# A two-layer vision tower on one core: turning of h before the output, values before the context, gate marks in PSUM, pixels in two transfers

## The chip, the cores and the metric

The kernel runs on one core of a Trainium2 chip. The core has five engines that run side by side and wait for each other by semaphores: TensorE (PE in the profile; its weight loads are PEld), VectorE (DVE), ScalarE (ACT), GpSimd (POOL) and SyncE (SP), which issues most transfers here. The metric is the device time of one execution in microseconds. Most executions of a kernel agree within 0.3%.

## The reference

32 images of 64 x 64 x 3 are cut in patches of 16 x 16, 16 to an image: 512 tokens of 768 numbers. All is in fp32.

```python
h = patches @ W + b + pos_emb                              # 512 tokens x 192
h = layernorm(h + attention(h, Wq, Wk, Wv, Wo))            # 12 heads of 16, an image (16 tokens) at a time
# second layer: 8 experts, the two greatest of each token count
probs = softmax(h @ Wg.T + bg); top_w, top_idx = top_k(probs, 2)
combine = zeros(tokens, 8).at[top_idx].add(top_w)
hw = (h @ A.T + ba) * combine                              # 8 experts x rank 16
qkv = h @ Wqkv.T + bqkv + 2 * (hw @ Bm + combine @ bb)
h = layernorm(h + softmax(q @ k.T / 4) @ v @ Wproj.T + bproj)
```

## The kernel before

The tokens are four tiles of 128 (eight images each). A tile in a layer is a unit: units 0 to 3 are the first layer's tiles, units 4 to 7 the second's, so unit u of the second layer (a gated unit) needs the normalised h of unit u - 4. LAST is 7. The program of each engine is written out by hand, and the order of each engine's work is fixed by it; semaphores carry the data between engines. TensorE's loop over t = 0 to 6 does most of unit t, the context and output of unit t - 1 and the first steps of unit t + 1:

- turn_h(t + 1) (L477) transposes h of the next unit into PSUM (bank T, or G for units 1 and 3). For a gated unit it waits for GpSimd's normed. ScalarE's turned_h (L264) copies it to hT.
- queries_keys (L516) computes, in two parts, the queries and the rest of the keys (bank QK); gate(t + 1) (L541), between the two parts for t = 3 to 6, the adapter's A products and the expert logits in bank G, columns 0 to 135.
- other_images (L559) writes the mask into the scores' banks S: it waits until VectorE has read the last scores.
- context(t - 1) (L586) multiplies the turned probabilities of the unit before with its values, 24 small products, into the low columns of bank CX.
- values(t) (L530) fills bank V; ScalarE's values (L282) copies it out, after the next keys or adapter copies.
- turn_gated(t + 1) (L553) transposes VectorE's hw and comb, into bank G; ScalarE's turned_gated copies both.
- scores(t) (L570) waits for the queries, for VectorE's spread keys kxa and GpSimd's kxb.
- first_keys(t + 1) (L496) writes the first keys to the high columns of CX. It waits for hT, for `cx_ok` of unit t - 1 (VectorE has read the context out of CX) and for a gated unit for the adapter's copies.
- output(t - 1) (L603) waits for the turned context and writes bank Y.

VectorE's loop (L434) does, in this order: residual(t - 2) from bank Y, two_greatest(t + 1) (the marks of the two greatest logits: `zap` and `chosen`), moments(t - 2), weighted(t + 1) (`comb`, `hw`), context(t - 1) (`rden`, `cx`), turned_context(t - 1), softmax_shift(t), spread_keys(t + 1) and turned_probs(t). The marks are all in SBUF. ScalarE's loop (L312) does values(t - 1), exps(t - 1), turned_h(t + 1), keys(t), gate_exps, queries(t), turned_gated(t + 1). GpSimd's does spread_keys(t) (`kxb`) and normed(t - 2) (three instructions, the last writes `h`).

At the start TensorE runs 37 products on a tile of zeros (`idle`), then the 24 embeddings, six chunks of 128 pixels for each of four tiles. A chunk is one transfer of [all tokens of the chunk | its rows of W], 704 columns, the even chunks issued on SP and the odd ones on ScalarE's queue.

## Time and profile before

| | us |
|---|---|
| median of 3 runs | 71.17 (71.03 to 71.39) |
| the profiled execution | 71.45 |
| its span | 69.2 |
| TensorE products busy | 60.9 (88%) |
| TensorE weight loads busy | 52.1 (75%) |
| VectorE busy | 45.1 (65%) |
| ScalarE busy | 27.6 (40%) |
| GpSimd busy | 26.4 (38%) |

The span is the time between the first and the last instruction that the trace shows; the execution's own time is 2.25 us longer. Products of TensorE overlap, so that a busy row is longer than the distance from its start to the next one's start; distances of starts are what adds up.

### The profile page before, as it was taken

How to read it: one execution, taken by the hardware profiler on the slowest of the kernel's cores; microseconds unless marked ns; L12 is line 12 of the kernel's file. 1: busy time of each engine (PE TensorE's matmuls, PEld its weight loads, DVE VectorE, ACT ScalarE, POOL GpSimd, SP SyncE). 2: the span in 40 equal slices, each digit the busy share in tenths (PEclk: the TensorE clock that was granted, in tenths of full speed). 3: DMA queues.
4: the chain of work that ended last, by engine and by line, in shares of the span. 5: the costliest groups of instructions: out<-in, count | busy, mean ns of one | idle time of the engine just before them, and what ended most of it. 6: DMA issues, size and time to landing. Idle time of an engine off the chain costs nothing.

```text
span 69.2 us, 1891 instructions
## 1 busy us (share of the span) xinstructions
PE 60.9 (88%) x749; PEld 52.1 (75%) x749; DVE 45.1 (65%) x129; ACT 27.6 (40%) x89; POOL 26.4 (38%) x53
## 2 busy tenths in 40 slices
PE   3999999999979999996799969999999999989500
PEld 4999999877757987784499838985998598879400
DVE  3800000541576998969987799689968987896740
ACT  0280000034783765722491519453925484060000
POOL 6995003004114038406800573048206815810440
PEclk9999999999999999999999999999999999999996
DMA  0899999910000000000000000000000010010011
GB/s 0 236 408 413 369 291 310 245 27 0 0 0 0 0 9 0 0 0 0 9 0 0 5 0 5 0 9 0 0 0 0 9 57 0 0 57 9 0 57 57
DMA packets 2586, 4.47 MB, mean 65 GB/s; under 512 B 265, under 2 KB 1481, under 8 KB 2578
## 3 DMA queue, kind: packets, MB, share of 16 engines
q1 hardware_dynamic: 2002, 3.08, 14.8%
q10 hardware_dynamic: 576, 1.28, 5.0%
q8 instruction: 6, 0.10, 0.7%
q14 instruction: 2, 0.02, 0.1%
HBM read 3.96 MB, written 0.39 MB: 63 GB/s over the span
## 4 chain that ended last, share of the span: by engine, by line
PE 64%; DVE 20%; issue 6%; ACT 4%; POOL 1%; POOLq 1%; DVEq 0%
PE ps_qk L524 8%; PE ps_cx L513 7%; PE ps_v L538 7%; PE ps_t L468 6%; PE ps_cx L600 6%; PE ps_y L611 5%; PE ps_qk L472 3%; PE ps_g L549 3%; PE ps_cx L472 3%; PE ps_v L472 3%; DVE sc L344 2%; DVE chosen L407 2%; PE ps_y L472 2%; DVE top L342 2%; DVE probT L349 2%
## 5 line engine op out<-in xcount | busy, mean ns | idle before, releaser
L229 POOL TENSOR_TENSOR kxb<-k,head 64x512 f32<-64x512 f32 x8 | 8.3, 1034 | 28.3 <-ACT k L274 28.3
L290 ACT ACTIVATE vy<-ps_v 32x192 f32<-32x192 f32 x30 | 9.8, 328 | 2.7 <-PE ps_v L538 2.3
L524 PE MATMUL ps_qk<-hT,weights 97*128 97x128 f32 (+2 forms) x60 | 8.6, 274 | 0.0
L524 PEld LDWEIGHTS ps_qk<-hT,weights 97*128 97x128 f32 (+2 forms) x60 | 7.7, 190 | 0.0
L538 PE MATMUL ps_v<-weights,hT 97*128 97x192 f32 (+2 forms) x32 | 7.4, 352 | 0.0
L468 PE MATMUL ps_t<-idle 128*128 128x128 bf16 x65 | 6.0, 271 | 1.0 <-DVE idle L423 1.0
L333 DVE TENSOR_TENSOR h<-ps_qk,pos 128x192 f32<-128x192 f32 x1 | 0.4, 358 | 9.4 <-PE ps_qk L472 9.4
L468 PEld LDWEIGHTS ps_t<-idle 128*128 128x128 bf16 x65 | 5.6, 125 | 1.1 <-DVE idle L423 1.0
L242 POOL TENSOR_SCALAR h<-y,mv,rstd 128x192 f32<-128x192 f32 x6 | 6.2, 1026 | 0.7
L342 DVE TENSOR_REDUCE top<-ps_s 128x12 f32<-128x384 f32 x8 | 4.4, 556 | 2.9 <-PE ps_s L582 2.7
L513 PE MATMUL ps_cx<-hT,weights 97*128 97x128 f32 (+2 forms) x32 | 5.6, 296 | 0.7
L513 PEld LDWEIGHTS ps_cx<-hT,weights 97*128 97x128 f32 (+2 forms) x32 | 4.2, 189 | 2.6 <-issue 2.1
L600 PE MATMUL ps_cx<-vy,probT 128*32 128x68 f32 x192 | 5.4, 226 | 0.7 <-DVE probT L349 0.7
L266 ACT ACTIVATE hT<-ps_t 96x256 f32<-96x256 f32 x6 | 2.3, 379 | 9.1 <-PE ps_t L485 8.9
L337 DVE TENSOR_TENSOR kxa<-ps_cx,head 128x512 f32<-128x512 f32 x8 | 5.5, 682 | 0.6 <-PE ps_cx L513 0.6
L611 PE MATMUL ps_y<-weights,cxT 96*128 96x192 f32 (+1 forms) x28 | 5.8, 329 | 0.0
L296 ACT ACTIVATE prob<-sc 128x384 f32<-128x384 f32 x8 | 4.2, 523 | 4.0 <-DVE sc L344 3.9
L538 PEld LDWEIGHTS ps_v<-weights,hT 97*128 97x128 f32 (+2 forms) x32 | 5.0, 189 | 0.9 <-issue 0.2
L600 PEld LDWEIGHTS ps_cx<-vy,probT 128*32 128x32 f32 x192 | 4.0, 109 | 1.7 <-DVE probT L349 1.0
L349 DVE STREAM_TRANSPOSE probT<-prob 128x384 f32<-128x384 f32 x8 | 4.6, 578 | 0.7 <-ACT prob L296 0.6
L274 ACT ACTIVATE k<-ps_qk 64x128 f32<-64x128 f32 x8 | 2.2, 273 | 7.1 <-PE ps_qk L524 7.0
L237 POOL TENSOR_TENSOR rstd<-veps,minus_half 128x1 f32<-128x1 f32 x8 | 4.5, 568 | 0.7
(102 smaller groups left out, 127.7 us busy)
## 6 DMA issues: line engine op xcount, KB each, us to landing
xw<-in_xw ACTq DMA_DIRECT2D x3, 352.0 KB, 5.8
xw<-in_xw SPq DMA_DIRECT2D x3, 352.0 KB, 5.3
weights<-in_w SPq DMA_DIRECT2D x2, 288.0 KB, 8.1
weights<-in_w SPq DMA_DIRECT2D x1, 576.0 KB, 9.0
out<-h SPq DMA_DIRECT2D x4, 96.0 KB, 1.6
lb<-in_lb SPq DMA_DIRECT2D x1, 288.0 KB, 7.4
posb<-in_posb ACTq DMA_DIRECT2D x1, 192.0 KB, 8.2
weights<-in_gw SPq DMA_DIRECT2D x1, 102.0 KB, 7.7
```

Source lines behind the costliest of these rows:

```text
L229: pool.tensor_tensor(kxb[:, u], k2[:, u].unsqueeze(1).to_broadcast([DB, GROUP, P]), head4[0:DB].unsqueeze(2).to_broadcast([DB, GROUP, P]), ...
L242: pool.tensor_scalar(h[:, u + TILES], y[:, u], mv[:, u, 0:1], rstd[:, u], ALU.subtract, ALU.mult).then_inc(norm_ok, 1)
L290: last = act.activation(vy[32 * m:32 * m + 32, u % 2, :, m, 0:HD], V[32 * m:32 * m + 32, 0:D].rearrange("p (h d) -> p h d", h=HEADS), ACT. ...
L342: dve.tensor_reduce(top[:, u], scores_ps, AX_X, ALU.max).then_inc(top_ok, 1)
L349: dve.transpose(probT[:, u].rearrange("p h q -> p (h q)"), prob[:, u].rearrange("p h k -> p (h k)")).then_inc(pT_ok, 1)
L468: pe.matmul(T[:, 0:P], idle[:], idle[:], start=True, stop=True)
L472: last = pe.matmul(embedding_bank(g)[:, 0:D], xw[:, c, g * P:(g + 1) * P], xw[:, c, TOKENS:XW], start=(c == 0), stop=(c == FC - 1))
L513: last = pe.matmul(CX[:, K1:K1 + P], w[:, KC:KC + P], a, start=(i == 0), stop=(i == len(parts) - 1))
L524: last = pe.matmul(out[:, c:c + P], w[:, c:c + P], a, start=(i == 0), stop=(i == len(parts) - 1))
L538: last = pe.matmul(V[:, 0:D], a, w[:, VC:VC + D], start=(i == 0), stop=(i == len(parts) - 1))
L600: last = pe.matmul(out, probT[:, u, slot(hd)], vy[:, u % 2, hd], start=True, stop=True)
L611: last = pe.matmul(output_bank(u)[:, 0:D], cxT[0:rows, u, c, :], w[0:rows, c, OC:OC + D], start=(c == 0 and u != LAST), stop=(c == 1), ski ...
```

## The change

Five edits: TensorE turns the h of unit t + 2 at the end of iteration t, behind first_keys(t + 1) and ahead of output(t - 1), instead of at the start of iteration t + 1; values(t) goes ahead of other_images(t) and context(t - 1); ScalarE copies the turned h ahead of the exponentials; VectorE's residual(t - 1) goes to the end of iteration t and turned_probs(t - 1) to the start of the next. `zap` and `chosen` become free columns of PSUM bank G, and the memset of `zap` goes. The pixels of chunk 0 come in two transfers, half of the tokens with W first and the other half on ScalarE's queue; idle products are 31 instead of 37.

```diff
--- before.py
+++ after.py
@@ -31,7 +31,7 @@
 LORA_SCALE = 2.0
 ATT_SCALE = HD ** -0.5
 EPS = 1e-5
-WARM = 37
+WARM = 31
 NEG = -3.0e38
 TAKEN = -2.0e38
 OTHER_IMAGE = -1.0e30
@@ -56,6 +56,7 @@
 WC = OC + D
 ALLC = 2 * WC + ER + EXPERTS
 XW = TOKENS + D
+XA = TOKENS // 2 + D
 
 
 def slot(h):
@@ -116,8 +117,6 @@
         lg = sb("lg", [P, TILES, 2 * EXPERTS])
         t8 = sb("t8", [P, TILES, 8])
         rep = sb("rep", [P, TILES, 8])
-        zap = sb("zap", [P, TILES, 2 * EXPERTS])
-        chosen = sb("chosen", [P, TILES, EXPERTS])
         ge = sb("ge", [P, TILES, EXPERTS])
         gsum = sb("gsum", [P, TILES, 1])
         grec = sb("grec", [P, TILES, 1])
@@ -127,10 +126,14 @@
 
         S = bank("ps_s", 2)
         QK, V, CX, Y, T, G = [bank("ps_" + n) for n in ("qk", "v", "cx", "y", "t", "g")]
+
+        zap = G[:, 2 * P:2 * P + 2 * EXPERTS]
+        chosen = G[:, 2 * P + 2 * EXPERTS:2 * P + 3 * EXPERTS]
         scores_ps = S[:, S0:S0 + KEYS].rearrange("p (b k) -> p b k", b=HEADS)
         ctx_ps = CX[0:HALF, 0:CC * CS * CXW].rearrange("p (b d) -> p b d", d=HD1)
 
         xw_in = [sem(f"xw_in{c}") for c in range(FC)]
+        other_x_in = sem("other_x_in")
         posb_in, w1qk_in, w1vo_in, w2_in, gw_in, lb_in, bias_in, bb_in = [
             sem(n) for n in ("posb_in", "w1qk_in", "w1vo_in", "w2_in", "gw_in", "lb_in", "bias_in", "bb_in")]
         idle_ok, zero_id, ident_ok, head_ok, image_ok, const_ok, zero_v, vy_ready, power_ok, ones_ok, pads_ok = [
@@ -168,8 +171,9 @@
 
         @block.sync
         def _(sp):
-            for c in range(0, FC, 2):
-                sp.dma_start(xw[:, c], xw_d[c]).then_inc(xw_in[c], 16)
+            sp.dma_start(xw[:, 0, 0:XA], xw_d[0, :, 0:XA]).then_inc(xw_in[0], 16)
+            sp.dma_start(xw[:, 2], xw_d[2]).then_inc(xw_in[2], 16)
+            sp.dma_start(xw[:, 4], xw_d[4]).then_inc(xw_in[4], 16)
             sp.dma_start(w1[0:HALF, :, 0:VC], w1_d[:, :, 0:VC]).then_inc(w1qk_in, 16)
             sp.dma_start(weights[ONE:ONE + 1, 1, :], bias_d).then_inc(bias_in, 16)
             sp.dma_start(w1[0:HALF, :, VC:WC], w1_d[:, :, VC:WC]).then_inc(w1vo_in, 16)
@@ -251,6 +255,7 @@
 
         @block.scalar
         def _(act):
+            act.dma_start(xw[:, 0, XA:XW], xw_d[0, :, XA:XW]).then_inc(other_x_in, 16)
             act.dma_start(xw[:, 1], xw_d[1]).then_inc(xw_in[1], 16)
             act.dma_start(xw[:, 3], xw_d[3]).then_inc(xw_in[3], 16)
             act.dma_start(xw[:, 5], xw_d[5]).then_inc(xw_in[5], 16)
@@ -312,9 +317,10 @@
             for t in range(UNITS):
                 if t >= 1:
                     values(t - 1)
-                    exps(t - 1)
                 if t + 1 < UNITS:
                     turned_h(t + 1)
+                if t >= 1:
+                    exps(t - 1)
                 keys(t)
                 if gated(t + 1):
                     gate_exps(t + 1)
@@ -401,10 +407,10 @@
                 dve.tensor_scalar(rep[:, g, 0:2], t8[:, g, 0:2], t8[:, g, 0:1], None, ALU.subtract).then_inc(rep_ok, 1)
                 dve.wait_ge(lg_ok, g + 1)
                 dve.wait_ge(rep_ok, g + 1)
-                dve.match_replace(out=zap[:, g], in_to_replace=rep[:, g], in_values=lg[:, g],
+                dve.match_replace(out=zap, in_to_replace=rep[:, g], in_values=lg[:, g],
                                   imm_value=TAKEN).then_inc(zap_ok, 1)
                 dve.wait_ge(zap_ok, g + 1)
-                dve.tensor_tensor(chosen[:, g], zap[:, g, 0:EXPERTS], lg[:, g, 0:EXPERTS],
+                dve.tensor_tensor(chosen, zap[:, 0:EXPERTS], lg[:, g, 0:EXPERTS],
                                   ALU.not_equal).then_inc(chosen_ok, 1)
 
             def weighted(u):
@@ -413,7 +419,7 @@
                 dve.reciprocal(grec[:, g], gsum[:, g]).then_inc(grec_ok, 1)
                 dve.wait_ge(grec_ok, g + 1)
                 dve.wait_ge(chosen_ok, g + 1)
-                dve.scalar_tensor_tensor(out=comb[:, g], in0=ge[:, g], scalar=grec[:, g], in1=chosen[:, g],
+                dve.scalar_tensor_tensor(out=comb[:, g], in0=ge[:, g], scalar=grec[:, g], in1=chosen,
                                          op0=ALU.mult, op1=ALU.mult).then_inc(comb_ok, 1)
                 dve.wait_ge(comb_ok, g + 1)
                 dve.tensor_tensor(hw[:, g], G[:, 0:ER].rearrange("p (e r) -> p e r", e=EXPERTS),
@@ -425,15 +431,14 @@
             dve.memset(cxT[ONE:ONE + 1, :, 1, :], 1.0).then_inc(ones_ok, 1)
             dve.memset(lg[:], NEG).then_inc(pads_ok, 1)
             dve.memset(rep[:], NEG).then_inc(pads_ok, 1)
-            dve.memset(zap[:], NEG).then_inc(pads_ok, 1)
             for g in range(TILES):
                 embedded(g)
             dve.wait_ge(head_ok, 3)
-            dve.wait_ge(pads_ok, 3)
+            dve.wait_ge(pads_ok, 2)
             spread_keys(0)
             for t in range(LAST):
-                if t >= 2:
-                    residual(t - 2)
+                if t >= 1:
+                    turned_probs(t - 1)
                 if gated(t + 1):
                     two_greatest(t + 1)
                 if t >= 2:
@@ -445,8 +450,9 @@
                     turned_context(t - 1)
                 softmax_shift(t)
                 spread_keys(t + 1)
-                turned_probs(t)
-            residual(LAST - 2)
+                if t >= 1:
+                    residual(t - 1)
+            turned_probs(LAST - 1)
             moments(LAST - 2)
             context(LAST - 1)
             softmax_shift(LAST)
@@ -469,7 +475,11 @@
 
             def embed(c, g):
                 pe.wait_ge(xw_in[c], 16)
-                last = pe.matmul(embedding_bank(g)[:, 0:D], xw[:, c, g * P:(g + 1) * P], xw[:, c, TOKENS:XW],
+                if c == 0 and g == TILES // 2:
+                    pe.wait_ge(other_x_in, 16)
+
+                x = g * P if g < TILES // 2 else g * P + D
+                last = pe.matmul(embedding_bank(g)[:, 0:D], xw[:, c, x:x + P], xw[:, c, TOKENS // 2:XA],
                                  start=(c == 0), stop=(c == FC - 1))
                 if c == FC - 1:
                     last.then_inc(emb_ps, 1)
@@ -629,20 +639,22 @@
             turn_h(0)
             embed(FC - 1, TILES - 1)
             first_keys(0)
+            turn_h(1)
             for t in range(LAST):
-                turn_h(t + 1)
                 queries_keys(t, BC)
                 if gated(t + 1):
                     gate(t + 1)
                 queries_keys(t, QC)
+                values(t)
                 other_images(t)
                 if t >= 1:
                     context(t - 1)
-                values(t)
                 if gated(t + 1):
                     turn_gated(t + 1)
                 scores(t)
                 first_keys(t + 1)
+                if t + 1 < LAST:
+                    turn_h(t + 2)
                 if t >= 1:
                     output(t - 1)
             queries_keys(LAST, BC)
@@ -669,7 +681,7 @@
 
 
     x = a["x"].reshape(IMAGES, side, PATCH, side, PATCH, CH).transpose(2, 4, 5, 0, 1, 3).reshape(FC, P, TOKENS)
-    xw = np.concatenate([x, a["L0_tok_W"].reshape(FC, P, D)], 2)
+    xw = np.concatenate([x[..., :TOKENS // 2], a["L0_tok_W"].reshape(FC, P, D), x[..., TOKENS // 2:]], 2)
     posb = np.stack([np.tile(a["L0_tok_pos_emb"], (P // NTOK, 1)), np.broadcast_to(a["L0_tok_b"], (P, D))], 1)
 
     def columns(q, k, v, o):
```

## Rows read from the trace of the kernel before

**Rows 1.** The page's first part: engine, busy us and share, instructions.

```profile
PE 60.9 (88%) x749; PEld 52.1 (75%) x749; DVE 45.1 (65%) x129; ACT 27.6 (40%) x89; POOL 26.4 (38%) x53
```

**Rows 2.** Chain of waits at the start: start us, us, engine, tensor, line, count.

```profile
1.04 4.13 PE ps_t L468 x37
...
5.91 0.64 PE ps_cx L472 x2
...
6.97 0.33 PE ps_y L472 x2
```

**Rows 3.** Timeline of PE, units 1 and 2: start, us, engine, line, operation, tensors, shapes.

```profile
18.73 1.05 PE L524 MATMUL ps_qk<-hT,weights 96*128 96x128 f32 x8
...
20.47 0.67 PE L600 MATMUL ps_cx<-vy,probT 128*32 128x68 f32 x24 [0.48 <-DVE probT L349]
...
22.51 0.71 PE L513 MATMUL ps_cx<-hT,weights 96*128 96x128 f32 x4
...
23.06 0.82 PE L611 MATMUL ps_y<-weights,cxT 96*128 96x192 f32 x4
...
27.18 0.71 PE L513 MATMUL ps_cx<-hT,weights 96*128 96x128 f32 x4
```

**Rows 4.** Timeline of PE: gate and turn_gated of t = 3, 4 and 6.

```profile
29.46 0.73 PE L549 MATMUL ps_g<-weights,hT 96*128 96x136 f32 x4
...
33.27 0.33 PE L556 MATMUL ps_g<-ident,hw 128*128 128x128 f32 x1 [0.97 <-DVE hw L419]
...
36.73 0.70 PE L549 MATMUL ps_g<-weights,hT 96*128 96x136 f32 x4
...
40.72 0.33 PE L556 MATMUL ps_g<-ident,hw 128*128 128x128 f32 x1 [0.64 <-DVE hw L419]
...
50.84 0.69 PE L549 MATMUL ps_g<-weights,hT 96*128 96x136 f32 x4
...
54.03 0.33 PE L556 MATMUL ps_g<-ident,hw 128*128 128x128 f32 x1
```

**Rows 5.** Timeline of DVE: chosen and comb in the gated units.

```profile
31.18 0.92 DVE L407 TENSOR_TENSOR chosen<-zap,lg 128x8 f32<-128x8 f32 x1
...
38.79 0.76 DVE L407 TENSOR_TENSOR chosen<-zap,lg 128x8 f32<-128x8 f32 x1
...
40.12 0.23 DVE L416 SCALAR_TENSOR_TENSOR comb<-ge,grec,chosen 128x8 f32<-128x8 f32 x1
...
52.51 0.17 DVE L407 TENSOR_TENSOR chosen<-zap,lg 128x8 f32<-128x8 f32 x1
...
53.25 0.40 DVE L416 SCALAR_TENSOR_TENSOR comb<-ge,grec,chosen 128x8 f32<-128x8 f32 x1
```

**Rows 6.** Line L172, the SP queue's pixel transfers: issue to landing.

```profile
DMA to landing us min/median/max: 4.0/5.3/6.7
```

**Rows 7.** Half a microsecond of the windows: busy us by engine, granted clock, DMA share, GB/s.

```profile
4.00:4.50 0.50, 0.50 (x7) 0.50 (x6) 0.00 (x0) 0.49 (x2) 0.50 (x2) 1.00 1.05 411
```

**Rows 8.** Chain of waits, unit 2.

```profile
23.22 0.65 PE ps_y L611 x4
...
23.88 0.22 PE ps_g L485 x2
...
24.10 0.89 PE ps_qk L524 x8
...
25.81 0.85 PE ps_v L538 x4
```

**Rows 9.** Timeline of DVE: context of unit 0.

```profile
21.20 0.25 DVE L354 RECIPROCAL rden<-ps_cx 96x16 f32<-96x16 f32 x1 [0.79 <-PE ps_cx L600]
...
21.49 0.42 DVE L356 TENSOR_TENSOR cx<-ps_cx,rden 96x256 f32<-96x256 f32 x1
```

**Rows 10.** Timeline of POOL: h of unit 4 and the spread keys of unit 3.

```profile
27.37 1.03 POOL L242 TENSOR_SCALAR h<-y,mv,rstd 128x192 f32<-128x192 f32 x1
...
31.03 1.03 POOL L229 TENSOR_TENSOR kxb<-k,head 64x512 f32<-64x512 f32 x1 [2.63 <-ACT k L274]
```

## The prediction

> **What bounds the kernel now.** I read the page's busy shares first: TensorE is busy for 60.9 of 69.2 us [rows 1], so in most places the time is its own instruction stream and a gain must either shorten that stream or close a gap in it. Then I walked its timeline unit by unit, with the chain of waits beside it for the lengths, and looked for the gaps. I call unit t's steps keys (first keys), turn, output, QK, mask (other_images), context, values, scores. The run falls into four stretches.
>
> The start: 37 idle products, then the embeddings. The idle products take 4.13 us, so one takes 0.11 us; an embedding takes 0.64 us at 5.9 us and 0.33 us at 7.0 us [rows 2]. So TensorE ran at the lower of its levels (1.2 GHz) at first and at the upper (2.4 GHz) from about 6.6 us, though the column of the granted clock shows 1.00 there too [rows 7].
>
> The ungated units t = 1, 2: one costs 27.18 - 22.51 = 4.67 us from keys to keys. In t = 1 the stream also stands for about half a microsecond before the context of unit 0, waiting for the turned probabilities [rows 3].
>
> The gated units t = 3 to 6: the clock of these is the distance from gate to the turn of its result (turn_gated). It is 33.27 - 29.46 = 3.81 us in t = 3, 40.72 - 36.73 = 3.99 us in t = 4, and 54.03 - 50.84 = 3.19 us in t = 6 (t = 5 has the same). The first two have a marked wait for VectorE's hw, 0.97 and 0.64 us; the last has none [rows 4]. The reason is in VectorE's rows: `chosen`, 128 x 8 elements, takes 0.92 us and 0.76 us in those, 0.17 us in t = 6 [rows 5]. The tail is not touched.
>
> **The change part by part**, against the profiled execution (71.45 us with a span of 69.2). Every time is in the old trace's scale.
>
> *Start.* Six idle products go: 6 x 0.11 = 0.67 us at the lower clock. For that to help, the pixels must be there. The old first transfer landed 4.0 us after its issue at 0.79, thus at 4.8 [rows 6], just before the old end of the idle products. It is 360 KB and shares the wire with an equal one: 720 KB. The new first one is 229 KB beside 229 KB of the other queue (131 KB of it the other half of the chunk), 458 KB. 262 KB less at 411 GB/s [rows 7] is 0.64 us: it lands at about 4.15, the last idle product ends at about 4.35. So embeddings start 0.64 us sooner, but until 6.6 us they run at half speed: 0.64 us of them are worth 0.32 us. Taken: 0.32. Ends: 0 (the smaller rows are slower and it lands at 4.8 as before) and 0.64 (the clock has risen by 4.3 us in a run; each idle product then gives back half, but the old kernel stood until 4.8 for its pixels). The extra issue on ScalarE's queue costs some 0.4 us there before work which has over a microsecond to spare; the later chunks are wanted 0.3 us sooner and the six of them land at 4.8 to 9.0, the first use of the last being at 12.5: nothing. posb comes up to 0.8 us later, behind 131 KB more; its sum has over 1 us before its first reader. Price without that cover: what exceeds it.
>
> *Values before mask and context, in t = 1 and 2.* Values (0.85 us, of which 0.65 is four products of 192 columns, two of them 0.33 as in an embedding, and 0.2 a gap to the small score products behind them) [rows 2, 8] fills the wait for the probabilities. t = 1: QK at 18.73, values at 18.73 + 0.89 = 19.62, mask at 20.37 (0.65 and a gap of 0.1), context at 20.58 instead of 20.47. The probabilities would be there at 20.5: ScalarE turns h during its idle wait for the shift, so the exponentials are not put off there. But values was also cover. Keys of the next unit overwrite the bank that the context is read from, and wait for VectorE's `cx`: the context starts at 20.47, `rden` at 21.20, `cx` ends at 21.91 [rows 3, 9], 1.44 us later, so keys can't start before context + 1.49. Behind the context there now stand only 0.61 (context) + 0.59 (scores) = 1.20 us: a new stall of 0.29. Keys of unit 2 start at 20.58 + 1.49 = 22.07 instead of 22.51: **gain 0.44**. In t = 2 there was no wait to fill: keys 0.55 (the start of the output comes that much behind theirs), turn 0.22, output 0.66, QK 0.89, values 0.74, mask 0.21 and 1.49 from context to keys make 4.76 us [rows 3, 8], against 4.67: **loss 0.10**. Queued behind the stalled keys are the turn and the output. Taken: 0.34 for both; ends 0.1 (no gap is saved before scores, 0.15 twice) and 0.5.
>
> *Turning of h before the output; t = 3.* The turn of unit 4 is the first that waits for a normalised h. In the old trace GpSimd's `h` ends at 28.40 [rows 10], just as TensorE has the output done. It is the last of a row of GpSimd instructions that starts when the spread keys kxb are done, and those follow QK of unit 2, which comes 0.44 us sooner: `h` ends at about 27.95. TensorE gets to the turn 0.55 us behind keys of unit 3 (26.84), at 27.39, and stands for 0.6 us, with the output behind it: turn 28.0, output 28.22, first half of QK 28.88, gate 28.88 + 0.45 = 29.33 instead of 29.46. **Loss 0.2** of the 0.34. In t = 3 to 5 the keys take 0.75 us from their start to the turn's, and `h` ends 0.24 to 0.39 us after that start, so the turn is not held: nothing. The output is put back by the 0.22 us of the turn and y with it; VectorE's residual now stands before the turned probabilities and waits for it, and the exponentials are put back by the 0.4 us of ScalarE's turned h. Both end before gate's logits are read (by about 0.2 us), and the context that needs the probabilities is now 1.1 us later: nothing; price without cover: what exceeds 0.2 us, per unit.
>
> *Gate marks in PSUM.* `chosen` of t = 3 runs from 31.18 to 32.10, and GpSimd's kxb from 31.03 to 32.06 [rows 5, 10]: `chosen`, which reads two tensors in SBUF, ends when kxb ends. `comb` is drawn out in the same way in t = 6, 0.40 us instead of 0.23 [rows 5]. The neighbours that read one tensor run at their usual length during kxb. With marks in PSUM both have only one SBUF input. The price is bounded by 0 below and by 0.25 - 0.17 = 0.08 for each of three instructions above (`rden`, 16 elements from PSUM, against `chosen` free, 8 from SBUF) [rows 5, 9]; I take 0.15 in all. The Trainium skill, "SBUF — State Buffer", section "SBUF: two separate sides", says that a VectorE instruction with two SBUF inputs and a GpSimd one that reads SBUF lock each other out for a whole instruction. By that rule PSUM takes them off the lock altogether; the trace agrees in the ends, 0.03 to 0.04 us apart.
> If any one SBUF input were enough to be held, rival B below would come out.
> Then gate to turn_gated is VectorE's path: in t = 6 3.19, less 0.40 - 0.23 = 0.17 of `comb`, plus 0.15: 3.17, and about 3.2 in t = 3. TensorE's own path there is the same within 0.1. **Gain t = 3: 3.81 - 3.21 = 0.60; t = 4: 3.99 - 3.20 = 0.79** (0.35 of this was a pause before the marks at 38.2 that nothing in the rows explains, and that may come elsewhere). t = 5 and 6: 0, ends -0.2 and +0.2. Behind turn_gated the keys wait for ScalarE's copies, 1.17 us as before, and the context's own `cx` (1.49 from a start 0.61 us before it) is covered.
>
> *Tail.* Residual of unit 5 before the probabilities of unit 6 puts those back 0.2 us; they end 0.4 us before their context: 0. The dropped memset lies in VectorE's idle start: 0.
>
> **Sum.** 0.32 + 0.44 - 0.10 - 0.20 + 0.60 + 0.79 = 1.85 us: 71.45 - 1.85 = 69.6 for an execution like the profiled one. That one stands 0.28 above the median of the runs (71.17); from the median it is 69.3. I say 69.4.
>
> **The rivals.**
> A. The sum holds but for the start and the pause: the small transfer lands no sooner, or the 0.35 us pause falls at another place of the gate's path. 71.17 - 1.85 + 0.32 + 0.35 = 70.0. For it: the smaller rows, and that the pause is unexplained. Against: 411 GB/s for large rows alone.
> B. The marks keep waiting for GpSimd (the lock goes by one SBUF input), and gate to turn_gated stays 3.8 to 4.0. The start and the units 1 to 3 alone: 0.32 + 0.34 - 0.20 = 0.46, 70.7 us. Against: bn_stats at 32.0 and hw, with one SBUF input, aren't stretched.
> C. Slower. Turn waits for h and everything is behind it: output, residual, then (new order) turned probabilities, the logits, moments, and so the next h but one. It decides when h ends later than 0.75 us after keys start; now it ends 0.24 to 0.39 after. If GpSimd's h slips by 1.2 us in units 4, 5 and 6, each loses 0.8 and the gate behind it as much: 3 x 0.8 = 2.4 against 1.85, 71.7 us. Against: moments get earlier when `chosen` shrinks, not later.
> D. Less is lost at the new waits: the context to keys wait and the h wait vanish because VectorE and GpSimd move up with the rest, and the clock rises early. 0.64 at the start, 0.6 in units 1 to 3, 0.60 and 0.79 make 2.6: 68.6 us. For it: the wait on `cx` is 0.29 us by a difference of two sums. Against: it is a chain of three instructions that nothing shortens.
>
> **How the numbers follow.** Forecast 0.58, A 0.19, B 0.08, C 0.05, D 0.10. The forecast's own spread is 69.0 to 69.8 by the bounds above. The range takes A and most of the way to D and leaves B out: 68.8 to 70.3. What a measurement of this kernel can tell from no change is about 0.5%, 0.36 us: faster is below 70.8. All of the forecast and D, nearly all of A and half of B lie there: 0.91. Same 0.04 (the rest of B), slower 0.05 (C).
>
> **What would show it.** `chosen` at 0.17 to 0.25 us in all four gated units and no idle time of TensorE at turn_gated above 0.1 us: the lock; if it stays near 0.9, B. First embedding at about 4.3 us and the first transfer landed by then: the start. TensorE idle 0.2 to 0.3 us before the keys of units 2 and 3, waiting for `cx`, and about 0.6 us before the turn of unit 4 waiting for `h`: the new waits. No idle time before the context of unit 0. Units 5 and 6 at 6.66 us each. I'd be wrong if VectorE became the bound of the gated units by its PSUM operands, or if idle time moved to the keys of units 5 to 7.

## The result, and the profile after

The changed kernel takes 68.79 us in the median of four executions (68.39 to 70.01), the kernel before 71.1 us beside it: a ratio of 0.967, 95% interval 0.956 to 0.978, 2.3 us less. A second set on another occasion gave 68.56 us (68.28 to 69.11) against 71.07, ratio 0.965 (0.960 to 0.970). I had forecast 69.4 (68.8 to 70.3): the right sign, and about half a microsecond too little. The first median lies just under the lower end of that range and the second 0.24 us under it. Ratios with intervals leave out executions that took over 1.5% more than the fastest of their kernel. The executions of one kernel spread by about a microsecond here, much more than the 0.3% of the opening section. The profiled execution took 68.39 us, its span is 66.2 us: 3.0 us less than before, more than the medians' difference, and the excess has its own cause (the start, below).

From the page and the chain of waits of the changed kernel (start us, us, what):

```profile
PE 58.4 (88%) x743; PEld 50.6 (76%) x743; DVE 42.8 (65%) x128; ACT 27.0 (41%) x89; POOL 26.4 (40%) x53
```

```profile
1.04 3.49 PE ps_t L474 x31
4.53 0.75 PE ps_qk L482 x2
5.28 0.38 PE ps_cx L482 x2
5.66 0.32 PE ps_v L482 x2
```


TensorE's busy share is the same 88% as in [rows 1]. The idle products end 0.64 us sooner than in [rows 2]. And the second embedding takes 0.38 us here, the one at the same place 0.64 there: the clock was at its upper level (2.4 GHz) from about 5.3 us instead of 6.6. This is read from the length of the embeddings; the column of the granted clock shows 1.00 for all of the start in both traces.

The timeline of TensorE, changed kernel: values, context and keys of t = 1, keys of unit 3, turn of unit 4, then gate and turn_gated of t = 3, 4 and 6 (they answer [rows 3] and [rows 4]).

```profile
18.63 0.82 PE L548 MATMUL ps_v<-weights,hT 96*128 96x192 f32 x4
...
19.59 0.67 PE L610 MATMUL ps_cx<-vy,probT 128*32 128x68 f32 x24
...
21.18 0.68 PE L523 MATMUL ps_cx<-hT,weights 96*128 96x128 f32 x4 [0.32 <-DVE cx L362]
```

```profile
26.01 0.68 PE L523 MATMUL ps_cx<-hT,weights 96*128 96x128 f32 x4 [0.32 <-DVE cx L362]
27.09 0.42 PE L495 MATMUL ps_t<-ident,h 128*96 128x128 f32 x2 [0.40 <-POOL h L246]
...
28.45 0.63 PE L559 MATMUL ps_g<-weights,hT 96*128 96x136 f32 x4
...
31.41 0.33 PE L566 MATMUL ps_g<-ident,hw 128*128 128x128 f32 x1 [0.41 <-DVE hw L425]
...
34.87 0.63 PE L559 MATMUL ps_g<-weights,hT 96*128 96x136 f32 x4
```

```profile
38.02 0.33 PE L566 MATMUL ps_g<-ident,hw 128*128 128x128 f32 x1
...
47.96 0.63 PE L559 MATMUL ps_g<-weights,hT 96*128 96x136 f32 x4
...
50.99 0.33 PE L566 MATMUL ps_g<-ident,hw 128*128 128x128 f32 x1
```


And of VectorE and GpSimd, answering [rows 5] and [rows 10]. The marks now show as ps_g.

```profile
29.87 0.17 DVE L410 MATCH_REPLACE8 ps_g<-rep,lg 128x16 f32<-128x16 f32 x1
30.08 0.17 DVE L413 TENSOR_TENSOR ps_g<-ps_g,lg 128x8 f32<-128x8 f32 x1
30.16 0.35 DVE L391 BATCH_NORM_STATS2 st<-y 128x6 f32<-128x192 f32 x1
...
30.81 0.22 DVE L422 SCALAR_TENSOR_TENSOR comb<-ge,grec,ps_g 128x8 f32<-128x8 f32 x1
...
36.69 0.17 DVE L413 TENSOR_TENSOR ps_g<-ps_g,lg 128x8 f32<-128x8 f32 x1 [0.23 <-DVE ps_g L410]
```

```profile
26.01 1.03 POOL L246 TENSOR_SCALAR h<-y,mv,rstd 128x192 f32<-128x192 f32 x1
29.92 1.04 POOL L233 TENSOR_TENSOR kxb<-k,head 64x512 f32<-64x512 f32 x1 [2.88 <-ACT k L279]
```


Four things are to be seen. `chosen` (30.08) runs right inside GpSimd's kxb (29.92 to 30.96) and takes 0.17 us instead of 0.92. Gate to turn_gated is 2.96, 3.15 and 3.03 us in t = 3, 4 and 6 instead of 3.81, 3.99 and 3.19. The two new waits stand where they were forecast: 0.32 us before the keys of units 2 and 3 for `cx`, 0.40 us (not 0.6) before the turn of unit 4 for `h`. And TensorE still stands 0.41 us for `hw` at turn_gated of t = 3, where the forecast had said 0.1 at most.

Since the executions differ in their start, I compare everything behind it by one distance, from the first product of the keys of unit 0 to the first of the keys of unit 7. I call it the body. All bodies and their units are taken from the timeline of TensorE (line of first_keys, and of gate and turn_gated). What comes behind the first keys of unit 7 takes 14.0 to 14.1 us to the end of the span in all nineteen traces.

| kernel | keys 0 at | body | unit t = 1, 2 | t = 3, 4, 5, 6 | gate to turn_gated, t = 3, 4, 5, 6 | median (range), us |
|---|---|---|---|---|---|---|
| before | 14.30 | 40.90 | 4.55, 4.67 | 7.26, 7.45, 6.66, 6.65 | 3.81, 3.99, 3.20, 3.19 | 71.1 (70.43 to 71.39) |
| changed | 13.32 | 38.84 | 4.21, 4.83 | 6.57, 6.62, 6.48, 6.48 | 2.96, 3.15, 3.03, 3.03 | 68.79 (68.39 to 70.01) |
| changed again (e16) | 14.01 | 38.87 | 4.20, 4.83 | 6.58, 6.64, 6.48, 6.48 | 2.96, 3.18, 3.03, 3.03 | 68.56 (68.28 to 69.11) |
| e1 orders and marks | 13.87 | 38.85 | 4.20, 4.84 | 6.58, 6.61, 6.48, 6.48 | 2.96, 3.16, 3.03, 3.03 | 68.97 (68.47 to 69.54) |
| e2 marks | 14.36 | 39.30 | 4.55, 4.67 | 6.52, 6.71, 6.59, 6.60 | 3.06, 3.24, 3.20, 3.19 | 69.62 (68.91 to 70.04) |
| e3 orders | 13.43 | 40.58 | 4.21, 4.83 | 7.33, 7.38, 6.59, 6.59 | 3.70, 3.93, 3.13, 3.14 | 70.73 (70.35 to 70.97) |
| e4 start | 13.31 | 40.92 | 4.56, 4.66 | 7.27, 7.46, 6.66, 6.66 | 3.80, 4.00, 3.20, 3.20 | 70.72 (70.22 to 75.69) |

The body is 2.06 us shorter. The bodies of one program repeat within 0.03 us (before and e4; changed, e16, e1), so a difference of 0.05 us in it can be read, where the times themselves differ by a microsecond from one execution to the next.

### The profile page after: what moved, and what is told of

Its sections match the earlier page's. It is cut to its first block, busy times and chain, and to the rows that moved or that the text cites. A ratio compares the mean times of both kernels' runs of the same rounds, so it can differ in the third digit from the quotient of the medians.

```text
span 66.2 us, 1880 instructions
## 1 busy us (share of the span) xinstructions
PE 58.4 (88%) x743; PEld 50.6 (76%) x743; DVE 42.8 (65%) x128; ACT 27.0 (41%) x89; POOL 26.4 (40%) x53
## 4 chain that ended last, share of the span: by engine, by line
PE 63%; DVE 15%; POOL 7%; issue 6%; ACT 3%; POOLq 1%; DVEq 0%
PE ps_qk L534 11%; PE ps_cx L523 9%; PE ps_y L621 6%; PE ps_t L474 5%; PE ps_cx L610 5%; PE ps_v L548 4%; PE ps_qk L482 4%; POOL kxb L233 3%; PE ps_cx L482 3%; PE ps_v L482 3%; PE ps_g L559 3%; PE ps_t L495 3%; PE ps_y L482 2%; DVE cx L362 2%; PE ps_g L566 2%
## 5 line engine op out<-in xcount | busy, mean ns | idle before, releaser
L548 PE MATMUL ps_v<-weights,hT 97*128 97x192 f32 (+2 forms) x32 | 6.6, 329 | 0.0
L474 PE MATMUL ps_t<-idle 128*128 128x128 bf16 x59 | 5.4, 268 | 1.0 <-DVE idle L429 1.0
L474 PEld LDWEIGHTS ps_t<-idle 128*128 128x128 bf16 x59 | 5.0, 125 | 1.1 <-DVE idle L429 1.0
L350 DVE TENSOR_TENSOR sc<-ps_s,top 128x384 f32<-128x384 f32 x8 | 4.5, 558 | 0.3
```

The lines of the kernel that those rows point to most:

```text
L474: pe.matmul(T[:, 0:P], idle[:], idle[:], start=True, stop=True)
L548: last = pe.matmul(V[:, 0:D], a, w[:, VC:VC + D], start=(i == 0), stop=(i == len(parts) - 1))
```

## Experiments: the parts one by one

**e1, e2, e3, e4.** The edits of the diff split into three: the start (31 products, two transfers), the marks (`zap`, `chosen` in PSUM), the orders (turn, values, turned h, residual). e1 is the changed kernel without the start, e2 to e4 the kernel before with one of the three.

```diff
# e2 alone
-        zap = sb("zap", ...); chosen = sb("chosen", ...)
+        zap = G[:, 2 * P:2 * P + 2 * EXPERTS]
+        chosen = G[:, 2 * P + 2 * EXPERTS:2 * P + 3 * EXPERTS]
# e4 alone
-WARM = 37
+WARM = 31
+            act.dma_start(xw[:, 0, XA:XW], xw_d[0, :, XA:XW]).then_inc(other_x_in, 16)
# e3 alone: the edits of the three loops; e1: e2 and e3
```

> The changed kernel with its start undone (37 idle products, the first chunk in one transfer). Theory (the start gave 0.98 us in the profiled execution, 0.32 of it by the six products and 0.66 because the clock rose earlier in that execution; the rest gave 2.0): keys of unit 0 at 14.3 us if the clock rises at 6.6 as in the trace before, and then 2.0 us less from there to the end: distance from keys of unit 0 to the end of the span 52.9 us, time about 69.1. Rival (the start edit and the rest are worth half each): that distance is 53.5 or more and the time is 69.6 or more.

> The kernel before with the marks in PSUM alone. Theory (the lock between chosen and kxb was the wait of t = 3 and 4; in t = 5 and 6 TensorE's own stream of 3.20 us from gate to turn_gated binds): gate to turn_gated 3.2, 3.2, 3.2, 3.2 us, chosen 0.17 in all four, time 71.1 - 0.6 - 0.8 = 69.7. Rival (marks and orders need each other): 70.3 or more.

> The kernel before with the new orders of TensorE, ScalarE and VectorE alone, marks in SBUF and the old start. Theory (VectorE's path binds the gated units while comb and chosen are locked): keys of unit 2 about 0.35 us sooner, gate of t = 3 about 0.1 to 0.2 sooner, gate to turn_gated still 3.8 in t = 3, 3.6 to 4.0 in t = 4 and 3.1 to 3.2 in t = 5 and 6; time 70.7 to 71.0. Rival (the orders give their 0.17 us in each of the last two units and move chosen off kxb): 70.3 or less.

> The kernel before with 31 idle products and the first chunk in two transfers alone. Theory (six products are 0.32 us of work whatever the clock does): time 70.8 in the median, the start of unit 0's keys 0.3 us before that of the kernel before when the clock rises at the same moment, the first embedding at 4.3 to 4.4. Rival (a sooner first embedding also makes the clock rise sooner): keys of unit 0 at 13.3 as in the changed kernel, time 70.2.

Measured: the table above. Marks alone shorten the body by 1.60 us, orders alone by 0.32, both by 2.05; 0.13 us is there only with both. Ratios to the kernel before: e1 0.975 (0.966 to 0.983), e2 0.984 (0.973 to 0.995), e3 0.998 (0.993 to 1.002), e4 1.001 (0.996 to 1.005). So the orders by themselves can't be told from no change in the time, and neither can the start. The theories of e1, e2 and e3 hold in the body. Why the pair is worth more shows in t = 5 and 6: with the marks alone TensorE's own stream binds (3.20), with the orders alone VectorE's path with its locked `comb` binds (3.14), with both 3.03.

For e4 the theory said 0.32 us in time and the rival 1.0. The trace of e4 looks like the rival's (keys of unit 0 at 13.31). The medians are 0.33 us apart (70.72 and 71.05), like the theory, but the interval of the ratio takes in both nothing and 0.3 us, so e4 alone doesn't show what the start is worth. The start of one and the same sequence moves with the moment at which the clock rises. The chain of waits of e3, with 37 idle products as before:

```profile
4.90 0.55 PE ps_qk L474 x2
5.45 0.33 PE ps_cx L474 x2
```


There the second embedding is already at 0.33 us, at 5.45 us into the span, while in the kernel before it took 0.64 us at 5.91 [rows 2]. With 37 products keys of unit 0 stood at 13.43, 13.87, 14.30, 14.31, 14.36, 14.41 and 14.43 us in seven traces. Of the 0.98 us between the two profiled executions, I put 0.32 us down to the six products and 0.66 us to the clock, as half of the 1.3 us by which it rose earlier; this is worked out and not measured apart.

**e5: what the lock looks at.** The changed kernel with `zap` back in SBUF; `chosen` still writes PSUM, but reads two SBUF tensors.

```diff
-        zap = G[:, 2 * P:2 * P + 2 * EXPERTS]
+        zap = sb("zap", [P, TILES, 2 * EXPERTS])
```

> The changed kernel with zap back in SBUF and chosen still in PSUM: chosen reads two tensors in SBUF and writes PSUM. Theory (an instruction with two SBUF inputs waits for GpSimd): chosen in t = 3 and 4 ends within 0.05 us of kxb's end, at 0.6 to 0.9 us, gate to turn_gated 3.5 to 3.9 there; comb, with chosen in PSUM, stays at 0.22. Rival (what counts is the output's place, or a writer and a reader of one SBUF tile behind each other): chosen 0.17 to 0.25 in all four.

The timelines of VectorE and of GpSimd in e5, t = 3 and 4:

```profile
30.03 0.92 DVE L413 TENSOR_TENSOR ps_g<-zap,lg 128x8 f32<-128x8 f32 x1
...
37.40 0.94 DVE L413 TENSOR_TENSOR ps_g<-zap,lg 128x8 f32<-128x8 f32 x1 [0.24 <-DVE zap L410]
```

```profile
29.88 1.03 POOL L233 TENSOR_TENSOR kxb<-k,head 64x512 f32<-64x512 f32 x1 [2.88 <-ACT k L279]
...
37.26 1.03 POOL L233 TENSOR_TENSOR kxb<-k,head 64x512 f32<-64x512 f32 x1 [3.73 <-ACT k L279]
```


`chosen` ends at 30.95 and 38.34, kxb at 30.91 and 38.29; the body is 40.35, 1.5 us of the gain gone (one execution, 69.87 us). In t = 5 `chosen` started 0.08 us ahead of kxb and took 0.18, and in t = 5 and 6 of the kernel before, also 0.08 us ahead, 0.17. So two SBUF inputs are enough, wherever the output goes, and starting first is enough to escape. That is the rule of the Trainium skill, "SBUF — State Buffer", section "SBUF: two separate sides"; the trace agrees.

**e6, e7, e8: the orders one by one**, each undone in the changed kernel (e6: exps ahead of turned_h on ScalarE; e7: turn_h behind output; e8: values behind mask and context).

```diff
# e6                              # e7                              # e8
-  turned_h(t + 1); exps(t - 1)   -  turn_h(t + 2); output(t - 1)   -  values(t); other_images(t); context(t - 1)
+  exps(t - 1); turned_h(t + 1)   +  output(t - 1); turn_h(t + 2)   +  other_images(t); context(t - 1); values(t)
```

> The changed kernel with the exponentials ahead of the turned h again on ScalarE. Theory: that edit gives nothing in the gated units after the turn's own move (h is turned 0.66 us sooner), and in t = 1 it hides the turned h in an idle wait: keys of unit 2 and 3 within 0.1 of the changed kernel's relative to keys of unit 0; time within 0.2 of 68.8. Rival (the order of the two copies is what takes 0.06 us off each gate): gate to the second half of QK back at 0.53 instead of 0.47 us.

> The changed kernel with the turn of the next h behind the output again. Theory (the turn of unit 4 waits for h and holds the output, the early turn frees the gate of its wait for hT): gate of t = 3 0.3 to 0.5 us sooner relative to keys of unit 3, but VectorE reaches the logits no sooner; gate held by hT by up to 0.5 in t = 4 and 5, since the exponentials now wait behind the turned h on ScalarE; time 68.8 to 69.2. Rival (the move costs only): 68.4 or less.

> The changed kernel with values behind mask and context again. Theory: the wait for probabilities before the context of unit 0 comes back (0.4 to 0.6 us in t = 1), the wait for cx before the keys goes (t = 2 4.7 instead of 4.83); gate to turn_gated 3.1 to 3.2 instead of 3.03 in t = 5 and 6; together 0.4 to 0.6 us slower, about 69.3. Rival (values' place is worth nothing in the gated units because VectorE's hw binds there): t = 5 and 6 stay at 6.48.

| kernel | keys 0 at | body | t = 1, 2 | t = 3, 4, 5, 6 | gate to turn_gated | median (range), us |
|---|---|---|---|---|---|---|
| e6 | 13.28 | 39.02 | 4.21, 4.82 | 6.62, 6.66, 6.53, 6.53 | 2.99, 3.22, 3.07, 3.08 | 68.88 (68.53 to 69.29) |
| e7 | 13.14 | 38.93 | 4.21, 4.83 | 6.34, 6.76, 6.57, 6.57 | 3.14, 3.30, 3.11, 3.10 | 68.70 (68.30 to 68.76) |
| e8 | 15.33 | 39.31 | 4.55, 4.72 | 6.72, 6.61, 6.53, 6.53 | 2.96, 3.16, 3.13, 3.13 | 70.07 (68.69 to 70.97) |

Undoing one order costs 0.1 to 0.5 us of the body: ScalarE's 0.18, the turn's 0.09, values' 0.47. Together these are 0.74 us, while all orders bring 0.46 on top of the marks (e2 against the changed kernel). So they overlap, or the fourth move, VectorE's residual behind and the turned probabilities ahead, costs something: it was never undone alone, and what it is worth is not shown. e6: its bounds hold, but not my theory that the edit gives nothing in the gated units; the rival is right, at 0.05 us per gated unit: the gate waited a little for the turned h (0.50 to 0.52 us from gate to the second half of QK, 0.47 in the changed kernel). e7: both halves are right at once. Undoing the early turn brings t = 3 from 6.57 to 6.34, the wait of the output behind the turn that waits for `h`, and costs 0.14 in t = 4 and 0.09 in t = 5 and 6. e8: the wait for the probabilities is back in t = 1 (0.34 longer), 0.11 us come off t = 2, and gate to turn_gated is 3.13 in t = 5 and 6. Its body is as expected; its times say little, because its pixels came late (below).

## Experiments: can the waits be moved away

**e9.** The turn of unit 3 ahead of the keys of unit 2, into their wait; the turn of unit 4 behind the output; moments ahead of the marks.

```diff
                 scores(t)
+                if t == 1:
+                    turn_h(t + 2)
                 first_keys(t + 1)
-                if t + 1 < LAST:
+                if t + 1 < LAST and t not in (1, 2):
                     turn_h(t + 2)
                 if t >= 1:
                     output(t - 1)
+                if t == 2:
+                    turn_h(t + 2)
# VectorE
+                if t >= 2:
+                    moments(t - 2)
                 if gated(t + 1):
                     two_greatest(t + 1)
-                if t >= 2:
-                    moments(t - 2)
```

> The changed kernel with three moves: the turn of unit 3 goes ahead of the keys of unit 2 (into their wait for cx), the turn of unit 4 goes behind the output again (it waits for h), and VectorE's moments go ahead of the two greatest (off the path from gate to hw). Theory: t = 1 shorter by 0.2 us, the gate of t = 3 0.3 to 0.4 sooner, gate to turn_gated 2.6 to 2.8 in t = 3 and 3.0 in t = 4, t = 5 and 6 at 6.4; from keys of unit 0 to keys of unit 7 38.0 us instead of 38.8, time 68.0. Rival (VectorE's in-order queue gives the moments back before the logits: t = 4 to 6 are bound by the turned probabilities in front of them): 38.6 or more, time as the changed kernel.

Body 39.04, not 38.0: t = 2 fell to 4.61 and t = 4 to 6.48, but t = 3 rose to 7.12 us, with 3.91 from gate to turn_gated. The timelines of VectorE and GpSimd in e9:

```profile
29.05 0.14 DVE L403 MAX8 t<-ps_g 128x8 f32<-128x8 f32 x1
29.23 0.23 DVE L405 TENSOR_SCALAR lg<-ps_g,t 128x8 f32<-128x8 f32 x1
29.37 0.97 DVE L407 TENSOR_SCALAR rep<-t 128x2 f32<-128x2 f32 x1
30.44 0.09 DVE L410 MATCH_VALUE_LOAD ps_g<-rep,lg 128x8 f32 x1
```

```profile
29.27 1.03 POOL L233 TENSOR_TENSOR kxb<-k,head 64x512 f32<-64x512 f32 x1 [2.57 <-ACT k L279]
```


`rep`, two elements, ran 0.97 us and ended at 30.34, kxb at 30.30. It has one SBUF input and an SBUF output. In the kernel before and in the changed one it had ended before kxb began; moving the moments put it there (with the turn of unit 4 moved but the moments not, in e7, the first read of the logits is 0.68 us ahead of kxb, here 0.22). So neither my theory nor my rival named the cause. The same section of the Trainium skill also lists VectorE instructions "in a 2-port perf mode" beside those with two SBUF inputs; I had left that half out of my working. No trace shows the mode itself. What the traces show is that this scalar operation from SBUF to SBUF is locked, and that bn_stats, which also reads one SBUF tensor, is not (30.16 in the changed kernel, 0.35 us inside kxb).

**e10, e11**: e9 with 27 idle products; and e9 with the second half of chunk 0 on SP's queue.

```diff
# e10                  # e11
-WARM = 31             -            act.dma_start(xw[:, 0, XA:XW], ...)
+WARM = 27             +            sp.dma_start(xw[:, 0, XA:XW], ...)   # behind the first half
```

> The kernel of e9_better with 27 idle products. The first transfer landed at 3.5 to 4.0 us in the runs so far, the last of 31 idle products started at 4.2. Theory: first embedding at 3.9 to 4.0, keys of unit 0 0.2 us sooner at the same rise of the clock, time 0.2 below e9_better. Rival (the embeddings overtake the pixels: chunk 1 landed at 5.5 to 5.9 us, once at 7.5): a wait of 0.3 us or more before the second chunk, time equal or above.

> The kernel of e9_better with the second half of chunk 0 on SP's queue behind the first half, so that chunk 1 is first on ScalarE's queue as in the kernel before. Theory (each queue gets about half of the wire): first half lands at 4.0 to 4.3 instead of 3.9, second half at 4.6 to 4.9, chunk 1 at 5.0 instead of 5.8; no wait of TensorE either way, time as e9_better within 0.2. Rival (the third embedding waits for the second half): a gap before the third embedding, 0.1 to 0.3 us slower.

Bodies 39.05 and 39.02, as e9. e10: 70.43 us (69.14 to 70.59), first embedding at 3.95, but keys of unit 0 at 15.00 in the trace, behind a posb that landed at 12.9. e11: 69.96 us (69.16 to 71.40); chunk 0 landed at 4.75 and TensorE waited 0.3 us for it, where with the second half on the other queue it had landed at 3.9. So what else the queue carries counts, not the size alone. Two or more of the four executions of each were over a microsecond above its fastest; neither is better.

**e12.** e9 with the eight greatest in PSUM too, so that `rep` reads PSUM, and with the old start.

```diff
-        t8 = sb("t8", [P, TILES, 8])
+        t8 = G[:, 2 * P + 3 * EXPERTS:2 * P + 4 * EXPERTS]
```

> The kernel of e9_better with the eight greatest (t8) in PSUM as well, so that rep reads PSUM, and with the start of the kernel before. Theory (rep, reading and writing SBUF, is locked out by kxb as a two-input instruction is): rep 0.22 us in all gated units, gate to turn_gated 2.9 to 3.1 in t = 3 instead of 3.91, from keys of unit 0 to keys of unit 7 38.2 us against 38.84 in the changed kernel; time with the old start 68.3 to 68.6. Rival (rep waited for something else): rep 0.9 in t = 3 again, 39.0.

> The kernel of e12 once more, beside the changed one: old start, the turns of units 3 and 4 moved, moments ahead of the marks, t8 in PSUM. Theory: 0.55 us less from the keys of unit 0 on, 0.32 us more at the start: fastest 68.2, all within 1.0 us, median 68.4 to 68.8, at or below the changed kernel. Rival: median 0.3 us or more above it.

The timelines of VectorE and GpSimd in e12:

```profile
30.61 0.21 DVE L403 TENSOR_SCALAR rep<-ps_g 128x2 f32<-128x2 f32 x1
```

```profile
30.50 1.04 POOL L230 TENSOR_TENSOR kxb<-k,head 64x512 f32<-64x512 f32 x1 [2.57 <-ACT k L275]
```


`rep` at 0.21 us, begun 0.11 us behind kxb and ended inside it: the lock is off. Body 38.29 us, units 4.21, 4.61, 6.37, 6.49, 6.48, 6.48; 68.63 us (68.25 to 68.97) with 37 idle products. Run again beside the changed kernel it took 68.80 us (68.61 to 69.04) against 68.56. That lies between the theory of e17 (at or below) and its rival (0.3 us or more above). With a body 0.58 us shorter (38.29 against 38.87) and a median 0.24 us longer, the old start cost 0.8 us there by these medians, and not 0.32. The ratios to the kernel before, 0.967 (0.963 to 0.972) and 0.965 (0.960 to 0.970), overlap: the two are level.

## Experiments: the start

The wide ranges of e8 to e11 led here. In e8's trace the chain of waits begins with a transfer:

```profile
1.21 6.25 DMA xw<-in_xw
...
7.50 0.59 PE ps_qk L482 x2
```


Chunk 1, issued at 1.21 us, landed at 7.46, where it landed at 5.9 in the changed kernel's trace, and TensorE waited half a microsecond for it. The later transfers of both queues were about two microseconds late. e13 keeps the two transfers and 37 products, e14 has 31 and one transfer, e15 is e9 with `t8` in PSUM and posb issued ahead of chunks 3 and 5.

```diff
# e13          # e14 (WARM stays 31)        # e15 (against e9)
-WARM = 31     -the two transfers            +            act.dma_start(posb[:], posb_d)...   # behind chunk 1
+WARM = 37     +one transfer of chunk 0      -            act.dma_start(posb[:], posb_d)...   # last
```

> The changed kernel with 37 idle products and its two transfers. Theory (the two transfers are harmless, what costs at times is that the embeddings start before the pixels are safe): first embedding at 4.96, executions within 1.2 us of each other, median 68.9 to 69.1. Rival (the small transfers and the longer queue on ScalarE make the late landings by themselves): some executions 1.5 us or more above the fastest.

> The changed kernel with 31 idle products and the first chunk in one transfer. Theory: TensorE stands from 4.35 us to the landing at 4.8, first embedding 0.1 us sooner than with 37; median 68.8 to 69.0; if the pause of 0.4 us puts off the rise of the clock, keys of unit 0 at 14.3 or later. Rival (the transfer's split gives nothing): same time as the changed kernel, 68.8.

> e9_better with t8 in PSUM, the new start, and posb issued ahead of chunks 3 and 5 on ScalarE's queue. Theory (late posb and late chunks are one thing, a slow wire in some executions, and posb's place moves only posb): fastest executions at 67.8 us, the spread as with e9_better. Rival (posb behind 131 KB more was what TensorE waited for): executions within 1.2 us of each other, median 67.9.

> The changed kernel once more. Theory (the two transfers for chunk 0 land late in some executions and nothing hides it with 31 idle products): fastest execution 68.3 to 68.5, at least one of six 1.5 us or more above it, median 68.8 to 69.5. Rival (the spread of e8 to e15 was of those kernels): all within 1.2 us.

| kernel | idle products | chunk 0 | first embedding | keys 0 at | body | median (range), us |
|---|---|---|---|---|---|---|
| e13 | 37 | two | 4.96 | 14.31 | 38.85 | 69.51 (68.74 to 71.76) |
| e14 | 31 | one | 4.79 | 14.29 | 38.83 | 69.19 (68.54 to 69.63) |
| e15 | 31 | two, posb early | 4.32 | 15.54 | 38.29 | 68.46 (68.11 to 70.05) |

e14: TensorE waits for the pixels as expected and nothing that can be told is won over e1, which has the old start (ratios 0.971 and 0.975). e13 says that 37 idle products don't protect: one execution took 71.76 us, so its theory falls. e15 had the fastest executions of all (68.11), but not the 67.8 of its theory; its spread of 1.9 us rules its rival out, and its trace caught an execution in which chunk 5 landed at 10.8 us. The changed kernel's own second trace (e16) shows the same thing in small:

```profile
2.67 9.21 DMA posb<-in_posb
...
12.02 0.60 POOL pos L229
...
12.64 0.37 DVE h L339
```


posb lands at 11.88 us instead of 10.9, its sum is made at 12.0, and keys of unit 0 start at 14.01 instead of 13.3. The timelines of GpSimd and VectorE show how little cover it had left, in the changed kernel's first trace and then in the kernel before:

```profile
11.02 0.59 POOL L229 TENSOR_TENSOR pos<-posb 128x192 f32<-128x192 f32 x1 [4.58 <-DMA posb<-in_posb]
...
11.95 0.36 DVE L339 TENSOR_TENSOR h<-ps_qk,pos 128x192 f32<-128x192 f32 x1 [8.48 <-PE ps_qk L482]
```

```profile
10.54 0.59 POOL L225 TENSOR_TENSOR pos<-posb 128x192 f32<-128x192 f32 x1 [4.10 <-DMA posb<-in_posb]
...
12.94 0.36 DVE L333 TENSOR_TENSOR h<-ps_qk,pos 128x192 f32<-128x192 f32 x1 [9.40 <-PE ps_qk L472]
```

The sum is ready 0.34 us before its first reader where it was 1.81 us before: it comes 0.5 us later, and the reader 1.0 us sooner. Yet of e16's six executions none was over 69.11 us, so the expected late one did not come. What makes transfers late in some executions stays open; so does whether two transfers make it more frequent. The counts point that way: some executions of every kernel that has them and six or more executions, e16 apart, were 1.5 us or more above its fastest, none of e1, e2, e3, e12, e14, e17 or of the kernel before; the changed kernel itself had one of ten (70.01 against 68.28). Late transfers are shown only where there is a trace (e8, e10, e15, e16). The longest executions of e4, e9 and e11 have none; they show a lower mean granted clock (0.951 to 0.972, against 0.996 in e8's trace and 1.000 in e15's), so they may have another cause.

## Why the prediction was right or wrong

| step | forecast, us | measured, us |
|---|---|---|
| start | 0.32 | 0.25 and 0.45 (medians less the body), 0.33 (medians of e4), 0.98 in the profiled pair |
| t = 1, keys of unit 2 | 0.44 | 0.34 |
| t = 2, keys of unit 3 | -0.10 | -0.16 |
| t = 3 up to gate | -0.20 | -0.16 |
| t = 3, gate to turn_gated | 0.60 | 0.85 |
| t = 4, the same | 0.79 | 0.84 |
| t = 5 and 6 | 0 | 0.17 and 0.17 |
| sum | 1.85 | 2.31 and 2.51 (medians), of it a body of 2.06 |

(The body's rows add to 2.05; the rest is rounding.) Everything that was said to move moved the way it was said to, but two signs came out otherwise: units 5 and 6 take 6.48 us and not 6.66, and TensorE stands 0.41 us at turn_gated of t = 3. Rivals B and C are out: the lock was the cause (e5) and nothing turned into a loss. Of A, the transfer did land sooner, at 3.9 us; the pause came back in part (below), but the time of 70.0 did not. The step that failed is the term of the gated units, taken as 1.39 us; it measured 2.03. The 0.64 us between them are 0.25 in t = 3, 0.05 in t = 4 and 0.34 in t = 5 and 6, and have three causes. By these medians the start accounts for little of the miss (0.25 and 0.45 us against 0.32), but the comparison with e17 gave 0.8; what it is worth stays uncertain.

First, the price of PSUM operands, on VectorE's path in t = 3 and 4. I took 0.15 us for three instructions, from `rden` against `chosen` [rows 5, 9]. It is nothing that can be measured: 0.17 and 0.17 for the marks and 0.22 for `comb`, against 0.16, 0.17 and 0.23 free of the lock in SBUF, and from the first read of the logits to `hw` 1.94 us in t = 6, where the kernel before has 2.12 with 0.17 of it the locked `comb`. `rden` is a reciprocal of 16 elements, a poor neighbour; the row to use was `lg`, which reads PSUM and took 0.23 beside `rep` at 0.22.

Second, "TensorE's own path there is the same within 0.1" and 0 for t = 5 and 6. I read the 3.19 us of t = 6 as VectorE's path. It was a tie: with the marks alone (e2) it stays at 3.19, so TensorE's own stream bound there too. In the changed kernel that stream had become shorter: I had the parts for it (the gap of about 0.1 us before values goes when values stands behind QK and not behind the small products of the context) and used them in t = 1 and 2 only. From the start of values to its second group TensorE takes 0.76 us behind the context and 0.65 behind QK, and e8 puts the whole at 0.10 us per unit.

Third, 0.06 us per gate from the turned h, which now is ready before the gate asks (0.47 us from gate to the second half of QK instead of 0.53). It takes both the early turn and the swap on ScalarE: e6 gives 0.05 of it back and e7 all of it (0.53). VectorE reads the logits sooner by as much, by 0.10 in t = 3 (0.67 us behind gate instead of 0.77), and that is the rest of what t = 3 brought beyond my sum: it stands at 3.06 in e2 and at 2.96 here. I had written that the swap costs nothing, and didn't ask what it brings.

Against these, t = 1 brought 0.10 less and t = 2 cost 0.06 more than forecast. The context began where the sum had it, 1.85 us behind QK, and `cx` ended 1.44 us behind it as before; but keys began 0.15 us after the end of `cx`, where I had allowed 0.05. The pause before the marks at t = 4, 0.35 us before, is there again at the same unit (0.23 us idle ahead of `chosen` at 36.69), and takes back 0.2 us of the gain (3.15 in t = 4 against 2.96). In every trace in which nothing is locked in t = 4, the way from the logits to `hw` is 0.2 to 0.4 us longer there than in t = 5; what it is stays open.

The estimate for the range failed by its lower end: I added the bounds of single terms against each other instead of letting the three that hang on one path move together. Of rival D, early clock and no new waits, only the clock came; the waits stood at 0.32, 0.32 and 0.40 us. That its 68.6 us is nearer to both medians than my 69.4 is luck, since the gain came from the gated units. And one "nothing" was read from the wrong kernel: posb's cover is 1.81 us in the kernel before but 0.34 in the changed one, and it is gone when posb is late (e16).

## What to carry to other kernels

When VectorE instructions of a few elements show times near that of a GpSimd instruction and end with it, look at their operands, not at their work: put one of them in PSUM: here the wait was gone at no cost that could be measured. But then check every neighbour that moves into the same stretch (`rep` in e9). An instruction moved into a wait was often somebody's cover: values filled one wait of 0.5 us and uncovered two of 0.3. And price an engine's stream anew in each place where its order changes; a tie between two engines, as in t = 5 and 6, hides a gain until both are shortened.

## What the runs showed of the hardware

- The moment at which TensorE's clock comes to its upper level differs between executions of one start: second embedding at 0.33 us at 5.45 us (e3), at 0.64 us at 5.91 (before), both after 37 idle products that begin at 1.04. It also differs between two executions of the changed kernel: by the length of the embeddings about 5.3 and 6.1 us (e16). With 37 products the keys of unit 0 moved by 1.0 us between traces (13.43 to 14.43), while the bodies of one program repeat within 0.03 us.
- A VectorE tensor_scalar from SBUF to SBUF of two elements that comes up behind a GpSimd instruction ends with it (0.97 us against 0.22), like one with two SBUF inputs (0.92 to 0.94). With its input in PSUM it took 0.21 (e12).
- PSUM as an operand in place of SBUF costs an 8- or 16-element VectorE instruction no measurable time (0.17 against 0.16 and 0.17 us).
- The same transfers land up to 2 us later in some executions (chunk 1 at 7.5 instead of 5.9 us, posb at 12.9 instead of 10.9).
